# A graph-attention kernel: two step buffers and five product buffers in place of three and four

## The chip, the cores and the metric

The kernel runs on one core of one Trainium2 chip. A core has engines that work on their own and wait for each other through semaphores: TensorE (PE in the profile), VectorE (DVE), ScalarE (ACT), GpSimd (POOL) and SyncE (SP), which here only issues DMAs. The metric is the device time of one execution in microseconds; lower is better.

## The reference

Two graph layers over 4096 nodes of 128 features and one adjacency matrix of 4096 x 4096. The first layer takes, for each node, the largest feature over its neighbours. The second, which the change touches, is an attention with four heads of 32 features:

```python
h = jnp.maximum(_layernorm(x, axis=-1), 0.0)
Wh = (h @ W).reshape(N, H, D)
s_src = jnp.einsum('nhd,hd->nh', Wh, a_src)
s_dst = jnp.einsum('nhd,hd->nh', Wh, a_dst)
e = s_src[:, None, :] + s_dst[None, :, :]
e = jnp.where(e >= 0, e, ALPHA * e)
e = jnp.where(adj[:, :, None] > 0, e, NEG_INF)
attention = jax.nn.softmax(e, axis=1)
h_prime = jnp.einsum('ijh,jhd->ihd', attention, Wh)
x = x + jax.nn.elu(h_prime.reshape(N, H * D))
```

## The kernel before, in words

The first layer and the preparation of the second fill the span up to about 784 us; they are not touched. Then `factored_attention` writes the softmax as two sums. Since e is s_src + s_dst on one side of zero and a fifth of it on the other, its exponential splits into a factor of i and a factor of j, and only which of the two applies depends on the pair. So TensorE sums the j factors over neighbours, once weighted by a 0/1 matrix "neighbour, and s_src + s_dst > 0" and once by the mask alone, and no exponential of a 4096 x 4096 matrix is taken.

The work is a loop of 8 sweeps (NSW): 4 groups of 1024 nodes i (`g`), and in each 2 pairs of heads (`a`). Sweep s has g = s // 2 and a = s % 2. A sweep runs over 32 chunks `c` of 128 nodes j (NC), and for one chunk three engines work in a row:

- ScalarE (`steps`, line 1161) makes a *step*, a 128 x 1024 tile for each head of the pair: Relu of a large multiple of s_src + s_dst, so zero or large. It goes into `step[n % NSB]`, n = 32 s + c, with room for both heads.
- VectorE (`make`) makes the *product* `hmat[n % NHB]`: the smaller of step and 0/1 mask. In 18 of 32 chunks (`both_by_act`) ScalarE makes both steps and VectorE takes both heads with one instruction (line 1204). In the other 14 (MIXED), spread evenly, ScalarE makes the second head's step alone; VectorE makes the first head's product from s_src itself (line 1207, no step needed) and the second's from the step (line 1210).
- TensorE (line 1138 for the products, 1141 for the mask) runs 24 matmuls for the chunk, 8 blocks of 128 nodes i by three, into eight PSUM banks that stay open over the sweep.

The order is held by counts. ScalarE may overwrite a step buffer when VectorE has made all of the chunk that read it, `act.wait_ge(hmat_ready, made(...))`; VectorE waits for the step (`step_ready`), and for the product buffer until TensorE is done with the chunk that held it (`hmat_free`; `swept` for the last chunk of a sweep). With three step buffers chunk n of ScalarE waits for product n - 3; with four product buffers product n waits for TensorE's chunk n - 4.

Each engine has one instruction order, written out by hand. Between the chunks of sweep s stands the rest of sweep s - 1: ScalarE copies four banks out (`clear`, line 1103) after its chunk 2, VectorE the other four after its chunk 1; VectorE adds up in ten parts (`add_up`) after chunks 4, 6, ... 22. In even sweeps from 2 on a group of nodes is finished: ScalarE takes two activations (`negative_exp`, lines 1172 and 1174) after chunk 24, and VectorE writes the output tile (`output`, lines 1260 and 1262) after chunk 28. SyncE loads the masks (2 MB pieces) and the s_src rows of the next group as the old ones come free. Behind sweep 7 the last clear, sums and output stand alone.

One step buffer and one product buffer have the same size: 128 partitions x 2 x 1024 x 2 bytes.

Of the kernel before, what the change touches and what calls it, by code (L numbers as in the profile page):

```python
# [30 lines left out]
def emit(nc, x_dram, adj_dram, w_dram, a_dram, adj_t_dram, out_dram):  # L31
# [25 lines left out]
    with ctx:  # L57
# [606 lines left out]
        with second:  # L664
# [184 lines left out]
            with nc.If(narrow == 1):  # L849
                factored_attention(nc, sem, sb, banks, v)  # L850
# [4 lines left out]
def factored_attention(nc, sem, sb, banks, v):  # L855
# [19 lines left out]
    NIG = N // IW  # L875
    GB = IW // P
    NSW = NP * NIG
    NHB = 4
    NSB = 3
    BIG = float(2 ** 30)  # L880
    WEIGHT = float(2 ** 11)
    THIRD = float(2 ** 40)
# [4 lines left out]
    with scope:  # L887
# [178 lines left out]

        step = [sb(f"step{i}", [P, 2, IW], BF16, scope) for i in range(NSB)]
        hmat = [sb(f"hmat{i}", [P, 2, IW], F16, scope) for i in range(NHB)]
        own = h2t[:, 0:GB * CO].rearrange("p (b e) -> p b e", b=GB)
# [18 lines left out]
        def both_by_act(c):  # L1088
            return mixed_to[c + 1] == mixed_to[c]

        def made(s, c):

            return s * (NC + MIXED) + c + 1 + mixed_to[c + 1]
# [11 lines left out]
        with nc.Block() as block:  # L1105
# [22 lines left out]
            def _(pe):  # L1128
                for s in range(NSW):
                    a = s % NP  # L1130
                    for c in range(NC):
                        pe.wait_ge(hmat_ready, made(s, c))
                        m = hmat[(NC * s + c) % NHB]
                        for b in range(GB):
# [15 lines left out]
            def _(act):  # L1150
                def steps(s, c):
                    g, a = s // NP, s % NP
                    n = NC * s + c
                    if c == 0:
                        act.wait_ge(srow_in[a], 16 * (g + 1))
                    if n >= NSB:
                        before = n - NSB
                        act.wait_ge(hmat_ready, made(before // NC, before % NC))
                    for k in range(2):
                        if k == 1 or both_by_act(c):  # L1160
                            nc.scalar.activation(step[n % NSB][:, k, :], srow[a][:, k, :], ACT.Relu,  # L1161
                                                 bias=dbig[:, c, 2 * a + k:2 * a + k + 1], scale=BIG).then_inc(step_ready, 1)
# [24 lines left out]
            def _(vec):  # L1187
                def make(s, c):
# [4 lines left out]
                    if a == 0 and c % PIECE == 0:  # L1193
                        vec.wait_ge(mask_in[c // PIECE], 16 * (g + 1))
                    if n >= NHB:
                        before = n - NHB
                        if before % NC == NC - 1:
                            vec.wait_ge(swept, GB * (before // NC + 1))
                        else:
                            vec.wait_ge(hmat_free, (NC - 1) * (before // NC) + before % NC + 1)  # L1200
                    m, st = hmat[n % NHB], step[n % NSB]
                    if both_by_act(c):
# [226 lines left out]
```

## Time and profile before

| | |
|---|---|
| time, median of 3 runs | 1264.82 us (1261.73 to 1264.86) |
| the profiled execution, its own time | 1261.12 us |
| its span, first to last instruction | 1259.5 us |
| TensorE busy | 1132.3 us, 90% |
| VectorE busy | 1128.9 us, 90% |
| ScalarE busy | 873.0 us, 69% |
| mean granted TensorE clock | 0.964 of 2.4 GHz |
| the sweeps in the span | 784 to 1238 us |

The busy shares are means over the whole span. The change acts in the last 475 us alone, so the rows below are read from there. A timeline row gives the start, the length, the engine, the line, the tiles and, in brackets, how long the engine stood before it and for whom. Instructions of one engine overlap a little: the record of one ends after the next has started.

### The profile page before, as it was taken

To read this page: it belongs to the slowest core of one execution; us is meant where nothing else is said; L and a number is where in the kernel's file an instruction comes from. 1 tells how busy PE (TensorE), PEld (TensorE's weight loads), DVE (VectorE), ACT (ScalarE), POOL (GpSimd) and SP (SyncE) were. 2 spreads that over 40 slices of the span, in tenths; PEclk is the share of its full clock that TensorE was granted. 3 is DMA by queue.
4 is the path that set the end of the run, shared out by engine and by line. 5 is a ranking of instruction groups with operands and counts; after the bars stand their busy time and mean duration, and the time that the engine had idled before them with its cause. 6 is when DMAs were issued, how large, how long until landed. Compare 5 with 4: busy or idle time off the path is not lost. (4 is left out here: it accounts for less than half of the span.)

```text
span 1259.5 us, 24935 instructions
## 1 busy us (share of the span) xinstructions
PE 1132.3 (90%) x9291; PEld 731.7 (58%) x9291; DVE 1128.9 (90%) x1443; ACT 873.0 (69%) x1142; POOL 66.1 (5%) x59
## 2 busy tenths in 40 slices
PE   3999999999999999899997372999999998999993
PEld 0344444444344444344443142999998998999893
DVE  6999999999899999799996478899999999999996
ACT  4766666656466566366631055999999999999993
POOL 3930000000000000000000004000000000000000
PEclk9999999999999999999999677899999999999997
DMA  8655455454355454445300025013403321250000
GB/s 279 220 171 183 136 169 171 148 163 139 122 181 179 140 170 143 140 135 168 102 35 2 2 90 232 17 35 135 169 2 113 141 102 40 104 202 12 18 2 18
DMA packets 36998, 148.90 MB, mean 118 GB/s; under 512 B 6645, under 2 KB 11381, under 8 KB 30709
## 3 DMA queue, kind: packets, MB, share of 16 engines
q1 hardware_dynamic: 36856, 147.02, 34.3%
q8 instruction: 88, 1.44, 0.5%
q14 instruction: 54, 0.43, 0.1%
HBM read 111.22 MB, written 35.72 MB: 117 GB/s over the span
## 5 line engine op out<-in xcount | busy, mean ns | idle before, releaser
L1138 PE MATMUL psum<-vals,hmat 128*128 128x165 f16 x4096 | 431.3, 237 | 41.1 <-DVE hmat L1204 26.2
L1141 PE MATMUL psum<-vals,mask 128*128 128x132 f16 x2048 | 423.0, 222 | 0.0
L1138 PEld LDWEIGHTS psum<-vals,hmat 128*128 128x128 f16 x4096 | 317.4, 97 | 52.0 <-DVE hmat L1204 30.2
L560 DVE TENSOR_TENSOR acc<-psum,acc 128x1024 f32<-128x1024 f32 x256 | 313.1, 1223 | 25.9 <-PE psum L319 14.4
L319 PE MATMUL psum<-pick,hparts 128*128 128x512 f16 x1024 | 267.1, 384 | 0.0
L350 PE MATMUL psum<-rest_pick,hparts 128*128 128x512 f16 x1024 | 251.4, 379 | 4.1 <-DVE acc L569 4.1
L248 ACT CAST code<-psum 128x512 f16<-128x512 f32 x256 | 150.0, 586 | 142.4 <-PE psum L304 142.2
L256 ACT CAST rest_code<-psum 128x512 f16<-128x512 f32 x256 | 151.5, 592 | 123.5 <-PE psum L338 123.4
L1161 ACT ACTIVATE step<-wh,dbig 128x1024 bf16<-128x1024 f32 x200 | 210.6, 1140 | 8.6 <-DVE hmat L1210 8.6
L1161 ACT ACTIVATE step<-srow,dbig 128x1024 bf16<-128x1024 f32 x200 | 210.3, 1138 | 9.0 <-PEq L943 5.8
L1141 PEld LDWEIGHTS psum<-vals,mask 128*128 128x128 f16 x2048 | 203.6, 99 | 0.0
L1204 DVE TENSOR_TENSOR hmat<-step,mask 128x2048 f16<-128x2048 bf16 x144 | 174.8, 1218 | 19.8 <-ACT step L1161 17.5
L319 PEld LDWEIGHTS psum<-pick,hparts 128*128 128x128 f16 x1024 | 100.6, 99 | 124.0 <-issue 8.5
L350 PEld LDWEIGHTS psum<-rest_pick,hparts 128*128 128x128 f16 x1024 | 99.6, 98 | 120.3 <-issue 6.0
L238 ACT CAST mask_t<-adjs 128x1024 f16<-128x1024 int32 x128 | 133.7, 1048 | 0.0
L304 PE MATMUL psum<-mask_t,rank_w 128*128 128x512 f16 x256 | 99.4, 388 | 21.3 <-ACT mask_t L238 13.9
L338 PE MATMUL psum<-rest,rank_rest 128*128 128x512 f16 x256 | 97.4, 380 | 0.0
L569 DVE TENSOR_TENSOR acc<-psum,acc 128x1024 f32<-128x1024 f32 x64 | 78.0, 1219 | 7.2 <-PE psum L350 5.6
L541 DVE TENSOR_SCALAR pick<-code 128x2048 f16<-128x2048 f16 x128 | 84.4, 701 | 0.0
L549 DVE TENSOR_SCALAR rest_pick<-rest_code 128x4096 f16<-128x4096 f16 x64 | 78.7, 1229 | 0.5 <-ACT rest_code L256 0.5
L1210 DVE TENSOR_TENSOR hmat<-step,mask 128x1024 f16<-128x1024 bf16 x112 | 76.6, 684 | 0.9 <-ACT step L1161 0.9
L336 PE MATMUL psum<-rest,count_rest 128*128 128x512 f16 x192 | 73.0, 380 | 1.9 <-ACT rest_code L256 1.7
(142 smaller groups left out, 714.9 us busy)
## 6 DMA issues: line engine op xcount, KB each, us to landing
adjs<-in_adj_t SPq DMA_DIRECT2D x128, 512.0 KB, 3.9
mask_t_dram<-mask_t SPq DMA_DIRECT2D x32, 1024.0 KB, 6.6
mask<-mask_t_dram SPq DMA_DIRECT2D x16, 2048.0 KB, 7.2
srow<-s_dram SPq DMA_DIRECT2D x4, 1024.0 KB, 5.3
wh<-s_dram SPq DMA_DIRECT2D x4, 1024.0 KB, 10.5
out_x<-wh SPq DMA_DIRECT2D x4, 512.0 KB, 3.2
last_row<-rest_code SPq DMA_DIRECT2D x64, 1.0 KB, 2.1
xs<-in_x SPq DMA_DIRECT2D x1, 256.0 KB, 3.0
```

The lines of the kernel that those rows point to most:

```text
L238: nc.scalar.copy(mask_t[u % 2][:, q, :], adjs[q][:]).then_inc(mask_ready, 1)
L248: nc.scalar.copy(code[half][:, q, s * GW:(s + 1) * GW], code_ps).then_inc(code_ready, 1)
L256: nc.scalar.copy(rest_code[u % RING][:, k // 4, k % 4, :], rest_code_ps).then_inc(rest_code_ready, 1)
L304: nc.tensor.matmul(code_ps, rank_w[:], mask_t[u % 2][:, q, s * GW:(s + 1) * GW], start=True, stop=True).then_inc(coded, 1)
L319: last = nc.tensor.matmul(near_ps[s % 2][:, side * GW:(side + 1) * GW], hparts[:, WIN * window(u) + q, k, :], pick[half][r][:, q % 2, side ...
L338: nc.tensor.matmul(rest_code_ps, rank_rest[:], part(q), start=(q == 0), stop=True, skip_group_check=True).then_inc(rest_coded, 1)
L350: last = nc.tensor.matmul(rest_ps[:, side * GW:(side + 1) * GW], hparts[:, WIN * window(u) + q, k, :], rest_pick[r][:, side, q, :], start= ...
L560: nc.vector.tensor_tensor(acc_of(u), near_ps[s % 2], acc_of(u), ALU.max).then_inc(maxed, 1)
L1138: nc.tensor.matmul(banks[b][:, k * CH:(k + 1) * CH], m[:, k, b * P:(b + 1) * P], vals[:, c, 2 * a + k, :], start=(c == 0 and k == 0), stop ...
L1141: last = nc.tensor.matmul(banks[b][:, 2 * CH:CO], mask[:, c, b * P:(b + 1) * P], vals[:, c, 2 * a:2 * a + 2, CB:CH], start=False, stop=(c ...
L1161: nc.scalar.activation(step[n % NSB][:, k, :], srow[a][:, k, :], ACT.Relu, bias=dbig[:, c, 2 * a + k:2 * a + k + 1], scale=BIG).then_inc(s ...
L1204: nc.vector.tensor_tensor(m[:], st[:], mask[:, c, :].unsqueeze(1).to_broadcast([P, 2, IW]), ALU.min).then_inc(hmat_ready, 1)
```

## The change

Two constants of `factored_attention`. ScalarE has two step buffers in place of three, and the ring of products between VectorE and TensorE has five in place of four. The memory they take together is the same. No instruction is added or removed; what changes is which earlier chunk two of the waits name.

```diff
-    NHB = 4
-    NSB = 3
+    NHB = 5
+    NSB = 2
```

The lines that use them:

```python
if n >= NSB:
    before = n - NSB
    act.wait_ge(hmat_ready, made(before // NC, before % NC))
...
if n >= NHB:
    before = n - NHB
...
m, st = hmat[n % NHB], step[n % NSB]
```

## Rows read from the trace of the kernel before

**Rows 1.** The page: span, and the two groups of ScalarE's steps.

```profile
span 1259.5 us, 24935 instructions
...
L1161 ACT ACTIVATE step<-wh,dbig 128x1024 bf16<-128x1024 f32 x200 | 210.6, 1140 | 8.6 <-DVE hmat L1210 8.6
L1161 ACT ACTIVATE step<-srow,dbig 128x1024 bf16<-128x1024 f32 x200 | 210.3, 1138 | 9.0 <-PEq L943 5.8
```

**Rows 2.** Waits of VectorE, ScalarE, TensorE, 784 to 1238 us: total, times, longest.

```profile
DVE hmat L1204 <- ACT step L1161: 17.5, 23, 2.8
DVE hmat L1210 <- ACT step L1161: 0.9, 3, 0.3
...
ACT step L1161 <- DVE hmat L1210: 11.9, 31, 1.5
...
PE psum L1138 <- DVE hmat L1210: 10.0, 10, 2.1
```

**Rows 3.** Stretches: sum over the sweeps, and two of 4 us; clock behind POOL.

```profile
sum 453.71, PE 432.75 PEld 422.07 DVE 431.61 ACT 437.91 POOL 0.00; mean PE 54.09 PEld 52.76 DVE 53.95 ACT 54.74 POOL 0.00
...
948.00:952.00 4.00, 1.92 (x20) 1.73 (x18) 4.00 (x5) 2.54 (x4) 0.00 (x0) 0.82 0.48 135
952.00:956.00 4.00, 4.00 (x48) 4.00 (x47) 3.60 (x4) 4.00 (x5) 0.00 (x0) 0.76 0.35 132
```

**Rows 4.** Timeline of ScalarE, sweeps 0, 1, 2 and 3.

```profile
784.49 52.09 ACT L1161 ACTIVATE step<-srow,dbig 128x1024 bf16<-128x1024 f32 x50 [5.76 <-PEq L943]
...
865.40 11.55 ACT L1161 ACTIVATE step<-wh,dbig 128x1024 bf16<-128x1024 f32 x11 [0.33 <-DVE hmat L1210]
...
936.63 1.04 ACT L1172 ACTIVATE wh<-wh 128x1024 f32<-128x1024 f32 x1
...
938.67 10.49 ACT L1161 ACTIVATE step<-srow,dbig 128x1024 bf16<-128x1024 f32 x10
950.62 5.31 ACT L1161 ACTIVATE step<-wh,dbig 128x1024 bf16<-128x1024 f32 x5 [1.46 <-DVE hmat L1210]
```

**Rows 5.** Timeline of VectorE, sweep 0: products 1, 3, 5, and 1 of sweep 1.

```profile
788.79 1.23 DVE L1204 TENSOR_TENSOR hmat<-step,mask 128x2048 f16<-128x2048 bf16 x1 [0.75 <-ACT step L1161]
...
791.91 1.23 DVE L1204 TENSOR_TENSOR hmat<-step,mask 128x2048 f16<-128x2048 bf16 x1
...
795.09 1.23 DVE L1204 TENSOR_TENSOR hmat<-step,mask 128x2048 f16<-128x2048 bf16 x1 [0.16 <-ACT step L1161]
...
840.85 1.23 DVE L1204 TENSOR_TENSOR hmat<-step,mask 128x2048 f16<-128x2048 bf16 x1 [0.82 <-ACT step L1161]
```

**Rows 6.** Timeline of VectorE, sweeps 2 and 3, to product 1 of sweep 4.

```profile
896.12 1.23 DVE L1204 TENSOR_TENSOR hmat<-step,mask 128x2048 f16<-128x2048 bf16 x1 [0.82 <-ACT step L1161]
...
945.10 1.23 DVE L1204 TENSOR_TENSOR hmat<-step,mask 128x2048 f16<-128x2048 bf16 x1
...
948.64 1.28 DVE L1207 SCALAR_TENSOR_TENSOR hmat<-srow,ndcol,mask 128x1024 f16<-128x1024 f32 x1
949.84 0.69 DVE L1210 TENSOR_TENSOR hmat<-step,mask 128x1024 f16<-128x1024 bf16 x1
...
954.99 1.22 DVE L1204 TENSOR_TENSOR hmat<-step,mask 128x2048 f16<-128x2048 bf16 x1 [0.40 <-ACT step L1161]
956.13 2.27 DVE L1103 COPY acc<-psum 128x462 f32<-128x462 f32 x4
...
968.24 1.23 DVE L1204 TENSOR_TENSOR hmat<-step,mask 128x2048 f16<-128x2048 bf16 x1 [0.36 <-ACT step L1161]
...
983.02 1.22 DVE L1204 TENSOR_TENSOR hmat<-step,mask 128x2048 f16<-128x2048 bf16 x1
984.15 0.70 DVE L1244 TENSOR_TENSOR bsum<-bsum,mean 128x528 f32<-128x528 f32 x1
984.77 1.22 DVE L1204 TENSOR_TENSOR hmat<-step,mask 128x2048 f16<-128x2048 bf16 x1
...
1010.30 1.22 DVE L1204 TENSOR_TENSOR hmat<-step,mask 128x2048 f16<-128x2048 bf16 x1 [0.82 <-ACT step L1161]
```

## The prediction

> **What bounds the kernel now.** The page comes first. It gives the span, 1259.5 us [rows 1], which is 1.6 us under the execution's own 1261.1 us, and the ScalarE line that writes the step buffers: 400 activations in two groups of 200 of 1.14 us each [rows 1]. All of the change lies in the eight sweeps (0 to 7), 784 to 1238 us. There the waits say who holds whom [rows 2]: VectorE waits for ScalarE's steps, 17.5 and 0.9 us; ScalarE waits for VectorE's products, 11.9 us in 31 places; TensorE waits 10.0 us for the second product of a chunk. No row has VectorE waiting for TensorE. The stretches of the sweeps show how tight this is [rows 3]: of 453.71 us ScalarE is busy 437.91, TensorE 432.75 and VectorE 431.61. Three engines are within 22 us of the whole, so a new wait of ScalarE has little to hide behind.
>
> The timeline then shows the form. Call a chunk B if ScalarE makes both its steps (18 of 32) and M if it makes one (14). The M chunks of a sweep are 2, 4, 6, 9, 11, 13, 15, 18, 20, 22, 25, 27, 29 and 31. In sweep 0 ScalarE runs 50 activations without a gap in 52.0 us, 1.04 each [rows 4], so it sets the pace: 3.12 us for a pair B, M. In the later sweeps VectorE also clears banks and adds up the sums of the sweep before. Between chunks 8 and 16 (968.24 to 983.02) it never stands, and ScalarE is held instead: the gaps of 0.33 us in its row [rows 4]. So ScalarE runs ahead while VectorE is busy with sums, and lives off the lead later. Step buffers are that lead.
>
> **What the change does.** The activation for chunk n may start when chunk n-2 is made, no longer n-3. VectorE may start chunk n when TensorE is done with n-5, no longer n-4. No instruction, byte or DMA is added; semaphores and counts stay.
>
> *The fifth ring slot* I cost at nothing, from 0 to a gain of 10 us. It helps only where VectorE waits for a slot, and the waits have no such row [rows 2]. The gain bound is TensorE's own 10.0 us behind the second product; I take 0, because those waits end with a product that was late, not with a slot.
>
> *The second step buffer.* The new loop runs ScalarE B, VectorE B, ScalarE's next chunk but one. Its length comes from rows. From the first activation of a B to VectorE's product: the third B of sweep 0 (chunk 3) starts after five activations, 784.49 + 5 x 1.04 = 789.69, and its product at 791.91, 2.22 us later; chunk 5 starts at 792.81, product at 795.09, 2.28 us [rows 4, 5]. I take 2.28. The product takes 1.23 [rows 5]. From a product's end to a held activation is 0.09 in one row (949.84 + 0.69 to 950.62) [rows 4, 6], and the hold can be no shorter than 0; I take 0.04. Loop: 2.28 + 1.23 + 0.04 = 3.55 us, against ScalarE's own 3.12 for the pair. Bounds: 3.45 to 3.62.
>
> That it bites is in rows already: in sweep 0 ScalarE starts chunk 5 at 792.81, but chunk 3 is made only at 791.91 + 1.23 = 793.14 [rows 5]. The new wait holds it 0.37 us there.
>
> The Trainium skill ("Trainium Kernel Development and Optimization", Best Practices) advises to double-buffer so that transfer and compute overlap. Taken for these two engines, two buffers would be enough and the sum below would be 0; by the rows it is 0.43 us for each such pair.
>
> *Sweep 0.* It has no sums. From the product of chunk 1 to that of chunk 1 of sweep 1 there are 14 loops, and 4 places where B follows B (2.08, ScalarE's own two activations): 14 x 3.55 + 4 x 2.08 = 58.02. Before: 840.85 - 788.79 = 52.06 [rows 5]. Loss 5.96.
>
> *An odd sweep*, from product to product (a row's successor starts 0.08 to 0.09 before its end when it does not wait; a B takes 1.14 so, the one-head product 1.20, the second product 0.60):
> - Chunk 1 to 8. The activation of chunk 4 now waits for chunk 2, which VectorE makes behind its clear: 2.28 + 1.14 + 2.18 (clear) + 1.20 + 0.69 + 0.04 = 7.53 from the activation of chunk 1 to that of 4 [rows 6]. Chunk 5 waits for 3: 1.13 more. Then one loop to 7, 3.55, and 2.08 to 8. Sum 14.29.
> - Chunk 8 to 16: VectorE sets the pace, 983.02 - 968.24 = 14.78 [rows 6]. A pair with a sum takes it 1.14 + 0.62 + 1.20 + 0.60 = 3.56, just over the loop, so nothing is lost while the sums last.
> - Chunk 16 to 17, B on B: the activation waits for chunk 15, which ends 0.09 after product 16 starts: 0.09 + 0.04 + 2.28 = 2.41, where the row has 984.77 - 983.02 = 1.75 [rows 6].
> - Chunks 17, 19, 21, 23: three loops, 10.65. 23 to 24, B on B: 2.08. 24 to 26, 28, 30 and chunk 0 of the next sweep: four loops, 14.20. Then 2.08.
>
> Sum 14.29 + 14.78 + 2.41 + 10.65 + 2.08 + 14.20 + 2.08 = 60.49. Before: 1010.30 - 954.99 = 55.31 [rows 6]. Loss 5.18.
>
> *An even sweep* (2, 4, 6) is the same to chunk 24: 44.21. There ScalarE makes two exponentials, 938.67 - 936.63 = 2.04 [rows 4]: 2.08 + 2.04 + 1.04 = 5.16 to chunk 26, and one loop to 28, 3.55. VectorE then writes the output: from product 28 to the first product behind the output is 948.64 - 945.10 = 3.54 [rows 6], then 1.20 + 0.60 to product 30, whose end holds the activation of chunk 0: 3.54 + 1.80 + 1.22 + 0.04 = 6.60, and 2.28 + 2.08 to product 1. Sum 44.21 + 5.16 + 3.55 + 10.96 = 63.88. Before: 954.99 - 896.12 = 58.87 [rows 6]. Loss 5.01.
>
> *The last sweep* is odd and ends at its chunk 31, so it lacks the last steps: some 0.3 less, 4.9. What is behind it (clear, sums, output) is the same work.
>
> Total: 5.96 + 3 x 5.18 (sweeps 1, 3, 5) + 3 x 5.01 + 4.9 = 41.4 us. Behind a held ScalarE stand its bank clears and exponentials; behind them VectorE's products, and TensorE last. TensorE covers nothing: it gets slack, 60.49 a sweep against at most 432.75 / 8 = 54.1 of work [rows 3].
>
> **Rivals.**
> *Faster: the ring was the limit.* TensorE stands in short, regular gaps behind second products. If these came from VectorE lacking a slot, five would cure them: at most 10.0 us [rows 2], 1255. It decides if VectorE is anywhere four chunks ahead of TensorE. Against it: no wait of VectorE for TensorE in 454 us, and the third step buffer's loss would still be there. Beside it stands a rule of the Trainium skill ("Perfetto Trace Analysis", Optimization Strategy): the same gap repeated on the engine that should be full can mean too few buffers. Read on TensorE, it speaks for the fifth slot; the rows put a late product there.
>
> *No change: two are enough.* If ScalarE's start were not held by the product (a loop at or below 3.12), nothing would be lost: 1265. For it: ScalarE is held only 11.9 us even now. Against it: 2.28 + 1.23 alone is 3.51, each from a row.
>
> *Slower still: TensorE's clock.* With products arriving more slowly TensorE has no backlog, so it stands some 2.3 us behind each clear (about 4.0 between products 1 and 2, less 1.7 of its work), and longer behind each output. In the rows, a stand of that kind ahead of 952 us is followed by a granted clock of 0.82 and 0.76 over 4 us each, partly at 1.2 in place of 2.4 GHz [rows 3]: (0.18 + 0.24) x 4 = 1.7 us of work lost. Ten such places (seven clears, three outputs) are 17 us if none is made good, 1321; with the slack of 6.4 us a sweep I would expect most to be made good, and half of it, 8 us, gives 1313. It decides where a lag reaches the next sweep's clear.
>
> **The numbers.** The sum is against the profiled execution: 1261.1 + 41.4 = 1302.5. The median shown, 1264.8, is 3.7 higher; on it the sum gives 1306.2. I say 1304. About 61 loops lie on the path; at 3.48 to 3.62 each they move it by 4 us either way, and the base by 2: 1297 to 1311. Chances: forecast 0.81, clock 0.11, no change 0.05, the ring 0.03. The range reaches down to 1290, for a loop at its lower bound with part of the losses hidden behind sums, and up to 1314, the clock at half its price. Outside it are no change, the ring and the dearer part of the clock case, under 0.2 together. About 0.3%, 4 us, is what a measurement of this kernel can tell from no change: faster 0.03, same 0.05, slower 0.92.
>
> **What would show it.** ScalarE's row of sweep 0 would break into pieces with gaps of 0.3 to 0.5 us ahead of almost each B, released by the two-head product, and last 58 us in place of 52. Product 1 to product 1: 60.5 for an odd sweep, 63.9 for an even one. ScalarE's waits for VectorE: from 11.9 to some 50 us. VectorE's waits for ScalarE grow by about 40 as well, and still none for TensorE. Chunks 8 to 16 keep 14.8 us. It is wrong if ScalarE's sweep 0 stays whole, if the loop differs from 3.55 by over 0.1, if chunks 8 to 16 lengthen too, or if TensorE's clock stays at the lower level and TensorE ends last.

## The result and the profile after

The changed kernel takes 1304.16 us (median of 4, 1303.12 to 1304.54) where the kernel before takes 1264.84: a ratio of 1.0316, 95% interval 1.0300 to 1.0332. It is slower by 39.3 us; 1304 was forecast. All times compared here and below are of executions in the usual state; one execution of one run below (three buffers for B chunks, three slots) came out in a slower one, 1515.68 us at a mean granted clock of 0.745, and is left out.

The page of the changed kernel, span and ScalarE's steps, beside [rows 1]:

```profile
span 1302.8 us, 24935 instructions
...
L1161 ACT ACTIVATE step<-srow,dbig 128x1024 bf16<-128x1024 f32 x200 | 215.9, 1140 | 29.7 <-DVE hmat L1204 12.1
...
L1161 ACT ACTIVATE step<-wh,dbig 128x1024 bf16<-128x1024 f32 x200 | 216.1, 1140 | 18.6 <-DVE hmat L1204 10.7
```

The instructions are as many and one activation is as long, 1.14 us. What has grown is the idle time ahead of them, and its releaser is new: the product of two heads (L1204). The waits of the sweeps, beside [rows 2]; columns are total, times, longest:

```profile
DVE hmat L1204 <- ACT step L1161: 55.3, 90, 2.8
DVE hmat L1210 <- ACT step L1161: 1.7, 3, 0.6
DVE hmat L1204 <- PE psum L1141: 1.2, 2, 0.6
...
ACT step L1161 <- DVE hmat L1204: 22.8, 70, 0.4
ACT step L1161 <- DVE hmat L1210: 19.5, 38, 2.0
...
PE psum L1138 <- DVE hmat L1210: 15.0, 13, 2.4
PE psum L1138 <- ACT acc L1103: 13.6, 7, 2.3
```

ScalarE waits for VectorE 42.3 us in place of 11.9, and VectorE for ScalarE 57.0 in place of 18.4. Both wait more, for each other, while neither has more to do: that is a loop between two engines. The third group of numbers is TensorE's, which now waits in all seven sweep changes for ScalarE to copy its banks out, 13.6 us in place of 2.6 in four: it has no work left over from the sweep before to do meanwhile. The row of before:

```profile
PE psum L1138 <- ACT acc L1103: 2.6, 4, 0.8
```

ScalarE's sweep 0, one row of 50 activations before [rows 4], is now in pieces:

```profile
786.61 5.30 ACT L1161 ACTIVATE step<-srow,dbig 128x1024 bf16<-128x1024 f32 x5 [5.76 <-PEq L943]
792.16 3.23 ACT L1161 ACTIVATE step<-srow,dbig 128x1024 bf16<-128x1024 f32 x3 [0.25 <-DVE hmat L1204]
795.64 3.23 ACT L1161 ACTIVATE step<-srow,dbig 128x1024 bf16<-128x1024 f32 x3 [0.25 <-DVE hmat L1204]
799.20 5.31 ACT L1161 ACTIVATE step<-srow,dbig 128x1024 bf16<-128x1024 f32 x5 [0.32 <-DVE hmat L1204]
804.86 3.23 ACT L1161 ACTIVATE step<-srow,dbig 128x1024 bf16<-128x1024 f32 x3 [0.35 <-DVE hmat L1204]
808.41 3.23 ACT L1161 ACTIVATE step<-srow,dbig 128x1024 bf16<-128x1024 f32 x3 [0.32 <-DVE hmat L1204]
...
844.62 5.30 ACT L1161 ACTIVATE step<-wh,dbig 128x1024 bf16<-128x1024 f32 x5 [0.39 <-DVE hmat L1204]
```

Each piece is a B and an M (three activations), or two B and an M (five). From one piece of three to the next it is 3.55 us, 804.86 to 808.41, where the engine alone would need 3.12. VectorE's product of the B lies between:

```profile
807.15 1.22 DVE L1204 TENSOR_TENSOR hmat<-step,mask 128x2048 f16<-128x2048 bf16 x1 [0.53 <-ACT step L1161]
```

That is 2.29 us to the product, 1.22 of product and 0.04 to the next piece. VectorE's rows give the sweeps, beside [rows 5, 6]: product 1 of sweeps 0 to 4, and between them chunks 8, 16, 17 and 28 of sweep 2.

```profile
790.90 1.23 DVE L1204 TENSOR_TENSOR hmat<-step,mask 128x2048 f16<-128x2048 bf16 x1 [0.75 <-ACT step L1161]
...
848.98 1.23 DVE L1204 TENSOR_TENSOR hmat<-step,mask 128x2048 f16<-128x2048 bf16 x1 [0.82 <-ACT step L1161]
...
909.54 1.23 DVE L1204 TENSOR_TENSOR hmat<-step,mask 128x2048 f16<-128x2048 bf16 x1 [0.83 <-ACT step L1161]
...
923.87 1.22 DVE L1204 TENSOR_TENSOR hmat<-step,mask 128x2048 f16<-128x2048 bf16 x1 [0.88 <-ACT step L1161]
...
938.65 1.23 DVE L1204 TENSOR_TENSOR hmat<-step,mask 128x2048 f16<-128x2048 bf16 x1
...
941.04 1.23 DVE L1204 TENSOR_TENSOR hmat<-step,mask 128x2048 f16<-128x2048 bf16 x1 [0.55 <-ACT step L1161]
...
962.49 1.23 DVE L1204 TENSOR_TENSOR hmat<-step,mask 128x2048 f16<-128x2048 bf16 x1 [0.53 <-ACT step L1161]
...
973.51 1.23 DVE L1204 TENSOR_TENSOR hmat<-step,mask 128x2048 f16<-128x2048 bf16 x1 [0.82 <-ACT step L1161]
...
1034.07 1.23 DVE L1204 TENSOR_TENSOR hmat<-step,mask 128x2048 f16<-128x2048 bf16 x1 [0.83 <-ACT step L1161]
...
1281.18 2.27 DVE L1103 COPY acc<-psum 128x462 f32<-128x462 f32 x4 [0.75 <-PE psum L1141]
```

| stretch | before | forecast | measured |
|---|---|---|---|
| loop B, M | 3.12 | 3.55 | 3.55 |
| sweep 0 (790.90 to 848.98) | 52.06 | 58.02 | 58.08 |
| odd sweep (973.51 to 1034.07) | 55.31 | 60.49 | 60.56 |
| even sweep (909.54 to 973.51) | 58.87 | 63.88 | 63.97 |
| chunk 1 to 8 | | 14.29 | 14.33 |
| chunk 8 to 16 | 14.78 | 14.78 | 14.78 |
| chunk 16 to 17 | 1.75 | 2.41 | 2.39 |

From product 1 of sweep 0 to the last clear it is 490.28 us (1281.18 - 790.90). Before, that clear starts 449.64 after product 1 at 788.79 [rows 5]:

```profile
1238.43 2.28 DVE L1103 COPY acc<-psum 128x462 f32<-128x462 f32 x4 [1.97 <-PE psum L1141]
```

The sweeps have grown by 40.6 us; 41.4 were forecast. The span has grown by 43.3: in this execution the sweeps also begin 2.1 us later, and from the last clear to the end it is 0.6 us longer. Nothing of the change lies in either place, and the medians differ by 39.3.

### The profile page after: what moved, and what is told of

Same layout as the page of the kernel before. It is cut to its first block and busy times, and to the rows that moved or that the text cites. A ratio compares the mean times of both kernels' runs of the same rounds, so it can differ in the third digit from the quotient of the medians.

```text
span 1302.8 us, 24935 instructions
## 1 busy us (share of the span) xinstructions
PE 1154.2 (89%) x9291; PEld 734.7 (56%) x9291; DVE 1133.2 (87%) x1443; ACT 884.6 (68%) x1142; POOL 66.0 (5%) x59
## 5 line engine op out<-in xcount | busy, mean ns | idle before, releaser
L1138 PE MATMUL psum<-vals,hmat 128*128 128x165 f16 x4096 | 447.7, 238 | 61.2 <-DVE hmat L1204 29.7
L1161 ACT ACTIVATE step<-srow,dbig 128x1024 bf16<-128x1024 f32 x200 | 215.9, 1140 | 29.7 <-DVE hmat L1204 12.1
L1161 ACT ACTIVATE step<-wh,dbig 128x1024 bf16<-128x1024 f32 x200 | 216.1, 1140 | 18.6 <-DVE hmat L1204 10.7
L1204 DVE TENSOR_TENSOR hmat<-step,mask 128x2048 f16<-128x2048 bf16 x144 | 176.2, 1224 | 56.5 <-ACT step L1161 55.3
```

The costliest lines, as they stand in the source:

```text
L1138: nc.tensor.matmul(banks[b][:, k * CH:(k + 1) * CH], m[:, k, b * P:(b + 1) * P], vals[:, c, 2 * a + k, :], start=(c == 0 and k == 0), stop ...
L1204: nc.vector.tensor_tensor(m[:], st[:], mask[:, c, :].unsqueeze(1).to_broadcast([P, 2, IW]), ALU.min).then_inc(hmat_ready, 1)
```

## The experiments

**Each half alone.** The changed kernel differs in two constants; the first two runs make one change each.

```diff
-    NSB = 3
+    NSB = 2
```

> Half of the change: two step buffers, the ring left at four. Theory (the second step buffer is the whole cost, the fifth ring slot is worth nothing): 1304 us within 2, sweep 0 from product 1 to product 1 58.0 us, VectorE still with next to no wait for TensorE. Rival (the fifth slot gives some of the loss back): slower than the whole change by up to 10 us, 1314.

Measured: 1302.94 us against 1263.49, ratio 1.0318 (1.0304 to 1.0332). That is the whole change, 1.0316. The waits are those of the whole change to the first decimal, 55.3, 22.8 and 19.5 us. So all of the loss is the third step buffer's.

```diff
-    NHB = 4
+    NHB = 5
```

> The other half: five ring slots, step buffers left at three (one buffer more in all). Theory (VectorE never waits for a slot): 1265 us within 2, sweeps of 55.3 and 58.9 us as before. Rival (the ring held VectorE and so TensorE): down to 1255, TensorE's waits behind the second product fall from 10.0 us.

Measured: 1264.56 us, ratio 1.0007 (0.9998 to 1.0016): no difference. TensorE's wait behind the second product, by which the rival for a faster kernel stood, is not cured:

```profile
PE psum L1138 <- DVE hmat L1210: 10.1, 10, 2.1
```

It was 10.0 us with four slots [rows 2]. By the Trainium skill ("Perfetto Trace Analysis", Optimization Strategy) the same gap repeated on the engine that should be full can mean too few buffers. Here the tile that TensorE waited for was not yet made, and another slot did not help: 10.1 us as before.

**The other way round.** Four step buffers, three ring slots, in the same memory.

```diff
-    NHB = 4
-    NSB = 3
+    NHB = 3
+    NSB = 4
```

> The change turned round: four step buffers and three ring slots. Theory (ScalarE's lead is what pays; the ring has a slot to spare): faster than before by some 5 us, 1260, since ScalarE's gaps in the sums' stretch (1.5 us in an odd sweep, 3.1 in an even one) shrink, while VectorE's floor of 54.5 us an odd sweep allows no more than 11 us in all. Rival (three slots are too few where TensorE starts a sweep late, behind the clears): VectorE waits for TensorE in each sweep and the time is 1268 or more.

Measured: 1257.86 us, ratio 0.9960 (0.9946 to 0.9973), faster than the kernel before. Both sides show in the trace. In sweep 1 ScalarE now runs the 45 activations behind its clear without a gap, where the sums used to hold it:

```profile
844.28 46.91 ACT L1161 ACTIVATE step<-wh,dbig 128x1024 bf16<-128x1024 f32 x45
```

And VectorE does wait for TensorE, at three slots, which it did not at four:

```profile
DVE hmat L1204 <- ACT step L1161: 7.7, 6, 2.8
DVE hmat L1207 <- PE psum L1141: 5.3, 17, 1.0
DVE hmat L1204 <- PE psum L1141: 2.4, 8, 0.6
```

The rival was right that three slots bite, 7.7 us of waits, and wrong on the time: the longer lead is worth more.

**The same memory, cut by kind.** Two whole buffers for B chunks and two half buffers for M chunks: a chunk with one step takes half a buffer, and the steps take the memory of three as before.

```diff
-        step = [sb(f"step{i}", [P, 2, IW], BF16, scope) for i in range(NSB)]
+        two_heads = [sb(f"step{i}", [P, 2, IW], BF16, scope) for i in range(2)]
+        one_head = [sb(f"one_step{i}", [P, 1, IW], BF16, scope) for i in range(2)]
...
+            turn = len(turns[kind])
+            step[n] = (two_heads if kind else one_head)[turn % 2]
+            step_before[n] = turns[kind][turn - 2] if turn >= 2 else None
+            turns[kind].append(n)
...
-                    if n >= NSB:
-                        before = n - NSB
+                    before = step_before[n]
+                    if before is not None:
...
```

> The same memory as before, cut otherwise: two buffers for chunks with two steps and two of the same size in all for chunks with one step (a chunk with one step no longer takes a buffer for two), ring of four. Each chunk waits for the last but one of its own kind, so ScalarE may lead by four chunks where the kinds alternate. Theory (the count of chunks that ScalarE may lead by sets the loss): at or under before, some 1260 us, ScalarE's gaps of 0.33 us gone or smaller. Rival (the number of buffers that a two-step chunk finds is what counts, and it is two, as in the change): about 1304.

Measured: 1259.34 us, ratio 0.9971 (0.9959 to 0.9983). A B chunk finds two buffers, as in the changed kernel, yet the time is under that of before. So it is not the number of whole buffers that a B chunk finds; here its wait names a chunk four back where the kinds alternate, and ScalarE may lead by that much.

**Two buffers, but a shorter hold.** The changed kernel, with a B chunk's product made by two instructions and each half of a buffer awaited by itself.

```diff
-            return s * (NC + MIXED) + c + 1 + mixed_to[c + 1]
+            return 2 * (s * NC + c + 1)
...
-                    if n >= NSB:
-                        before = n - NSB
-                        act.wait_ge(hmat_ready, made(before // NC, before % NC))
                     for k in range(2):
                         if k == 1 or both_by_act(c):
+                            if n >= NSB:
+                                act.wait_ge(hmat_ready, 2 * (n - NSB) + 1 + k)
...
-                        vec.wait_ge(step_ready, stepped(s, c))
-                        nc.vector.tensor_tensor(m[:], st[:], mask[:, c, :].unsqueeze(1).to_broadcast([P, 2, IW]), ALU.min
-                                                ).then_inc(hmat_ready, 1)
+                        for k in range(2):
+                            vec.wait_ge(step_ready, stepped(s, c) - 1 + k)
+                            nc.vector.tensor_tensor(m[:, k, :], st[:, k, :], mask[:, c, :], ALU.min).then_inc(hmat_ready, 1)
```

> The changed kernel (two step buffers, five ring slots), but VectorE makes a two-step chunk's product by two instructions, one for each head, and ScalarE waits for each half of a step buffer by itself. Theory (the loop of 3.55 us costs the time, and it is so long because a two-step chunk holds its buffer until both steps and the whole product are done): the loop of one half is 1.24 + 0.69 + 0.04 = 1.97 us, under ScalarE's own 3.12, so sweep 0 goes back from 58.1 to some 52 to 53 us and most of the 40 us returns; VectorE pays about 1.1 us a sweep for the second instruction and ScalarE's lead stays shorter than with three buffers: 1277, between 1268 and 1288. Rival (two buffers are too few as such): 1304 or, with VectorE's extra work, 1312.

Measured: 1268.67 us, ratio 1.0041 to the kernel before (1.0028 to 1.0054). Some 34 of the 39 us are back with the same two buffers, at the low end of the range given. Sweep 0 of ScalarE is one piece again:

```profile
786.58 52.11 ACT L1160 ACTIVATE step<-srow,dbig 128x1024 bf16<-128x1024 f32 x50 [5.76 <-PEq L943]
```

52.1 us, as with three buffers [rows 4]. This tells the loop from the number: two buffers cost 39 us because each is held from the first of two steps to the end of a product of both. The 5.6 us that are left lie in the sweeps with sums: from product 1 to product 1 an odd one takes 56.1 us in place of 55.3. VectorE has an instruction more for each B there, and the lead is still short; which of the two costs how much no run here tells apart.

**The better cut once more, and the price of a slot.** Three runs more. First three buffers for B chunks and two halves for M chunks with three ring slots; the edit is shown against the run cut by kind:

```diff
-    NHB = 4
+    NHB = 3
...
-        two_heads = [... for i in range(2)]
+        two_heads = [... for i in range(3)]
```

> The same memory as before: three buffers for two-step chunks, one in all for the one-step chunks (two halves), three ring slots. Theory: ScalarE's lead is no shorter than with four whole buffers, so about as the change turned round, 1258 within 3, and VectorE waits for TensorE by the same 8 us of the three slots. Rival (one-step chunks limit it, two being fewer than there): ScalarE waits for the one-step product and the time is 1262 or more.

Measured: 1257.78 us, ratio 0.9958 (0.9943 to 0.9973), the same as four whole buffers, as expected. VectorE's products wait 9.9 us for TensorE, a little more than the 7.7 there. Then four step buffers with two slots, against the kernel before:

```diff
-    NHB = 4
-    NSB = 3
+    NHB = 2
+    NSB = 4
```

> Four step buffers and two ring slots: what a slot costs where it does bite. Theory (TensorE needs about 1.65 us a chunk against a pace of 1.73, so with two slots each late product meets a full ring): VectorE's waits for TensorE grow from 7.7 us at three slots to 25 to 60 us and the time is 1280 to 1315, and the slots from three to two cost more than all from three to five. Rival (the slot is nowhere the limit): 1258.

Measured: 1320.12 us, ratio 1.0441 (1.0425 to 1.0456), beyond the range given. VectorE's products wait 61.8 us for TensorE, just above the 25 to 60 expected; that TensorE would wait for VectorE in turn, 45.8 us in place of 10.0, was not in it:

```profile
DVE hmat L1207 <- PE psum L1141: 49.7, 94, 2.2
DVE hmat L1204 <- PE psum L1141: 12.1, 25, 1.1
...
PE psum L1138 <- DVE hmat L1210: 45.8, 108, 1.9
```

It has the form of the changed kernel's loss, one pair of engines further on: both engines of the ring wait for each other. That this is what carried the time beyond the range is read from the waits, not tested. Last, four and four, against the kernel before:

```diff
-    NSB = 3
+    NSB = 4
```

> Four step buffers and four ring slots, one buffer more than before. Theory (step buffers pay with falling worth: the second to third 39 us, the third to fourth 5; the ring of four never holds VectorE): 1256 within 2, a little under the change turned round, by part of the 7.7 us for which VectorE waits for TensorE there. Rival (three slots cost nothing): the same as the change turned round, 1258.

Measured: 1256.49 us, ratio 0.9944 (0.9931 to 0.9957), the fastest, with a buffer more in all. Its trace has no wait of a product for TensorE, so the difference to three slots, 1.4 us, has the size of a part of the 7.7 us there; the two intervals overlap, so it is not shown by the times.

| step buffers | ring slots | time, us |
|---|---|---|
| 2 | 5 | 1304.16 |
| 2 | 4 | 1302.94 |
| 3 | 5 | 1264.56 |
| 3 | 4 | 1264.84 (1263.49 beside the first four runs, 1263.04 beside the last four) |
| 4 | 4 | 1256.49 |
| 4 | 3 | 1257.86 |
| 4 | 2 | 1320.12 |

## Why the prediction was right, and where a step of it missed

- *The loop.* Forecast 3.55 us from 2.28, 1.23 and 0.04; measured 3.55, from 2.29, 1.22 and 0.04. (The bounds given for it are 3.45 to 3.62; its rows add up to 3.45, 2.22 + 1.23, and 3.60, 2.28 + 1.23 + 0.09.) That it would bite was in the rows of before: ScalarE's chunk 5 started 0.33 us before chunk 3 was made [rows 4, 5]. Read so, a trace of three buffers already tells what two will cost. The run with the shorter hold shows that the length of the loop is the cause.
- *The sum by stretches.* Sweeps of 58.08, 60.56 and 63.97 us against 58.02, 60.49 and 63.88. Where VectorE adds up, chunks 8 to 16, nothing was lost, as forecast: a pair takes it some 3.56 there.
- *The fifth slot at nothing.* Right by the run of the ring alone. The trace of before had no wait of VectorE for TensorE in the sweeps, and that was enough.
- *The last sweep: the term that was mis-sized.* 4.9 us was forecast. From product 1 (1222.54) to VectorE's last clear (1281.18) it is 58.64 where it was 55.15 before, 3.5 us. The two products 1, of before and of the changed kernel:

```profile
1183.28 1.23 DVE L1204 TENSOR_TENSOR hmat<-step,mask 128x2048 f16<-128x2048 bf16 x1 [0.39 <-ACT step L1161]
...
1222.54 1.23 DVE L1204 TENSOR_TENSOR hmat<-step,mask 128x2048 f16<-128x2048 bf16 x1 [0.83 <-ACT step L1161]
```

  Up to its last product it lost 4.7 us, nearly as forecast, but behind it VectorE stands only 0.75 us for TensorE in place of 1.97: TensorE at the slower pace has no backlog to work off, which the forecast used for the clock and left out here. That is 1.2 us, more than the difference between 41.4 and 40.6; the other sweeps came out up to 0.1 us longer each.
- *The number.* That 1304.16 lies so near 1304 is in part luck. The sum was 0.8 us too large for the sweeps, and 1304 was put between two bases 3.7 us apart, 1302.5 and 1306.2.
- *TensorE's stand and its clock.* It was put behind the clear, some 2.3 us between products 1 and 2. TensorE stands 2.31 us at four of the seven changes of sweep, but ahead of chunk 0: it cannot start it until ScalarE has copied the first bank out, which it does behind its own chunk 2. After the stand that ends at 911.05 the granted clock falls; after one as long that ends at 1035.58 it does not:

```profile
911.05 0.31 PE L1138 MATMUL psum<-vals,hmat 128*128 128x165 f16 x2 [2.31 <-ACT acc L1103]
1035.58 0.31 PE L1138 MATMUL psum<-vals,hmat 128*128 128x165 f16 x2 [2.31 <-ACT acc L1103]
...
912.00:916.00 4.00, 4.00 (x37) 4.00 (x38) 4.00 (x6) 3.53 (x5) 0.00 (x0) 0.57 0.94 398
...
1036.00:1040.00 4.00, 4.00 (x54) 3.54 (x54) 4.00 (x6) 3.54 (x5) 0.00 (x0) 1.00 0.97 412
```

  For most of the first of these stretches TensorE is at 1.2 in place of 2.4 GHz, for longer than in [rows 3]. Such a fall is made good: sweep 1 with a mean clock of 0.97 and sweep 3 with 1.00 are both 60.56 us long.

```profile
848.98:909.54 60.56, 57.02 (x768) 53.55 (x768) 54.52 (x60) 55.66 (x55) 0.00 (x0) 0.97 0.30 114
...
973.51:1034.07 60.56, 56.14 (x768) 51.98 (x768) 54.52 (x61) 55.66 (x55) 0.00 (x0) 1.00 0.30 114
```

  So the rival of the slower clock had its mechanism but no price that these sweeps show.
- *The waits.* VectorE's for ScalarE grew by 38.6 us, about 40 forecast. ScalarE's for VectorE are 42.3, some 50 forecast: a row's gap counts from the end of the last record, which lies some 0.1 us behind the time from which the next activation could start (1.15 long at a pace of 1.04), so 0.43 us lost shows as 0.32. "Still none for TensorE" is not quite so: two waits of 0.6 us are put down to TensorE, at product 0 behind an output. With four slots they are the same, 1.2 us in two places, and ScalarE's step for that product ends 0.13 us before it starts (969.14 + 1.04 + 1.15 to 971.46 in the timeline), so they are ScalarE's as much.
- *Two are enough.* By the runs the third buffer is worth 39.5 us (1302.94 to 1263.49) and the fourth 6.5 (1263.04 to 1256.49). The Trainium skill ("Trainium Kernel Development and Optimization", Best Practices) advises to double-buffer so that DMA and compute overlap. Taken for two compute engines, as the prediction did, that would have left the time as it was, and the runs do not bear it out. Two whole buffers come close, at 1268.67, only where each is released by halves.

## What to carry to other kernels

A ring of n buffers between two engines adds a loop: fill, product and two hand-overs in n chunks. Add these up from the trace and compare them with what the slower engine needs for n chunks; if the loop is longer, both engines will wait, as here, and the trace shows waits in both directions. Which ring has slots to spare is read from who waits for a free slot, not from who stands; and where the sums of one stretch make one engine late, the buffers between are the lead that the other lives on later.

## What the runs showed of the hardware

Hand-overs between ScalarE and VectorE are short and steady: the loop of 3.55 us holds to 0.01 from each piece of three to the piece behind it, but for the first (3.48) and those across a change of sweep (3.61 or 3.62), with 0.13 us of it neither activation (1.04 + 1.15) nor product (1.23). A stand of TensorE of 2.31 us was followed by the lower clock in one sweep and not in another (0.57 and 1.00 over 4 us, above). Behind the outputs it was the same: a stand of 2.39 us ahead of 1092.48 was followed by 0.62 over 4 us, one of 2.40 ahead of 967.97 by 1.00. The lower mean clock of sweep 1 cost nothing against sweep 3, both 60.56 us long, where TensorE is busy for 56.14 us and has the rest to spare.
